# Decoder with linear attention, cross attention and experts: value products moved under the log products, first loads and split places rearranged

### What does this kernel compute?

```python
for i in range(6):                                  # linear attention and MLP
    xn = layernorm(x, ln1_w[i], ln1_b[i])
    q, k, v = heads8(xn @ wq[i]), heads8(xn @ wk[i]), heads8(xn @ wv[i])
    context = einsum('bhnd,bhne->bhde', softmax(k, axis=-2), v)
    x = merge(einsum('bhnd,bhde->bhne', softmax(q, -1), context)) @ wo[i] + bo[i] + x
    hdn = layernorm(x, ln2_w[i], ln2_b[i]) @ w1[i]  # 512 wide
    x = where(hdn >= 0, hdn, 0.01 * hdn) @ w2[i] + x
x = layernorm(x0 + x)
qp = x @ Wq.T                                       # cross attention, 16 heads
idx = argmax(qp @ ctx.T, -1)                        # one of 64 context rows a token
mk, mv = split(ctx[idx] @ Wkv.T)
x = layernorm(x + merge(softmax(heads16(qp) @ mk.T / sqrt(8)) @ mv) @ Wc.T)
# 32 experts (8 used a token, from 4 of 8 groups) and a shared one, 64 wide
x = layernorm(x + sum_e w[e] * (silu(x @ Wg[e].T) * (x @ Wu[e].T)) @ Wd[e].T + shared(x))
```

### What was edited?

In the cross stage the last three value products of a group are issued in the next turn, one after each of that turn's first three log products; the probabilities get two more buffers. The transposes of the sums go into a bank of their own (7) and come after the fourth log product. The scores come ahead of the second halves of the first four logits, the projection goes from before the value products to behind the third. VectorE and ScalarE follow in their orders: `inverse` after all maxima, the search before the product with the inverses, the keys before the residual, and the key blocks before the copies of the first half. In the attention stage the split of the next layer's weights goes from the front of a turn to its back on ScalarE and behind `stats2` on VectorE. The load of x has three pieces in place of two, and the bias is scaled later in the first turn. `DOWN_LAG` is 3 in both kernels.

```diff
-PROBS = 6
+PROBS = 8
+TAIL = 3
+PROJECT_AT = 2
@@ first loads, SyncE
-            sp.dma_start(X[:, GT:TILES, :], x_tok[:, GT:TILES, :]).then_inc(x_rest, 16)
+            sp.dma_start(X[:, GT:2 * GT, :], x_tok[:, GT:2 * GT, :]).then_inc(x_second, 16)
+            sp.dma_start(X[:, 2 * GT:TILES, :], x_tok[:, 2 * GT:TILES, :]).then_inc(x_rest, 16)
@@ attention turn, ScalarE
-                if split_layer(i):
-                    split(split_layer(i))
                 if n3.real:
                     leak(n3, 0)
...
+                if split_layer(i):
+                    split(split_layer(i))
                 if (i + 1).real:
...
                     scaled(i + 1, y, turn_a, 0, s_t1, s_y1, y1_hi, s_y1hi)
@@ cross turn, ScalarE
-                if (i - 2).real and not is_group(i - 2, last_group):
-                    cross_widen(i - 2)
...
                     cross_queries_out(i)
+                if (i - 2).real and not is_group(i - 2, last_group):
+                    cross_widen(i - 2)
+                if i.real:
                     cross_queries_high(i)
...
+                if i.real:
+                    cross_blocks(i)
                 if n.real:
                     cross_weights_out(n, 0)
-                if i.real:
-                    cross_blocks(i)
@@ attention turn, VectorE (first turn, then every turn)
+                    dve.wait_ge(x_second, 16)
+                if i.reg is None and i.off == 1:
                     dve.wait_ge(x_rest, 32)
-                    dve.tensor_scalar(bo_rows[:], bo_rows[:], 1.0 / HEADS, None, ALU.mult).then_inc(s_bo, 1)
                 if (i + 1).real:
                     stats1(i + 1)
-                if split_layer(i):
-                    split_low(split_layer(i))
...
                     stats2(n1)
+                if split_layer(i):
+                    split_low(split_layer(i))
...
+                if i.reg is None and i.off == 0:
+                    dve.wait_ge(x_rest, 32)
+                    dve.tensor_scalar(bo_rows[:], bo_rows[:], 1.0 / HEADS, None, ALU.mult).then_inc(s_bo, 1)
@@ cross turn, VectorE
                         head_max(n1, t)
-                        if t == 1 and n2.real:
-                            inverse(n2)
...
-                if (i + 1).real:
-                    cross_stats(i + 1)
+                if n2.real:
+                    inverse(n2)
...
+                if (i + 1).real:
+                    cross_stats(i + 1)
+                if i.real:
+                    cross_find(i)
+                    cross_one_hot(i)
                 if n2.real:
                     dve.wait_ge(cx["rect"], n2.done())
+                    dve.tensor_tensor(xo_t[:], den_ps(), xo_raw[:], ALU.mult).then_inc(cx["xo"], 1)
+                if i.real:
+                    cross_chosen(i)
+                    cross_keys_values(i)
                 if n2.real and not is_group(n2, last_group):
                     cross_residual(n2)
@@ cross turn, TensorE
                     log_max(n1, 0)
+                if n2.real:
+                    weighted(n2, XPAIRS - TAIL)
+                if n1.real:
                     log_max(n1, 1)
-                if n1.real and n2.real:
-                    turn_sums(n2)
+                if n2.real:
+                    weighted(n2, XPAIRS - TAIL + 1)
+                if n1.real:
+                    log_max(n1, 2)
+                if n2.real:
+                    weighted(n2, XPAIRS - TAIL + 2)
                 if i.real:
...
                     cross_turn_rows(i)
                 if n1.real:
-                    log_max(n1, 2)
                     log_max(n1, 3)
+                    if n2.real:
+                        turn_sums(n2)
...
+                if i.real:
+                    cross_scores(i)
+                if n1.real:
                     for p in range(4):
                         logits_t(n1, p, 1)
-                        if p == 0 and n2.real:
+                        if p == 1 and n2.real:
                             turn_inverses(n2)
-                if i.real:
-                    cross_scores(i)
...
-                if n2.real and not is_group(n2, last_group):
-                    if n1.real:
-                        pe.wait_ge(cx["hmaxs"], n1.done())
-                    cross_project(n2)
...
-                for p in range(XPAIRS):
+                for p in range(XPAIRS - TAIL):
                     if n1.real:
                         weighted(n1, p)
...
                     if i.real and p == MEMORY_AT:
                         cross_memory(i)
+                    if n2.real and not is_group(n2, last_group) and p == PROJECT_AT:
+                        if n1.real:
+                            pe.wait_ge(cx["hmaxs"], n1.done())
+                        cross_project(n2)
```

More of the change, by code:

```diff
@@ L91 @@
 DOWN_LAG = 3
-ROUTE_AT, WEIGHTS_AT = 4, 5
+ROUTE_AT = 4
 LAST_AT = 1
@@ L395, in decoder_kernel @@
         x_first, x_rest, x0_in, ln_in = sem("x_first"), sem("x_rest"), sem("x0_in"), sem("ln_in")
+        x_second = sem("x_second")
         wts_in = [sem("wts_in0"), sem("wts_in1")]
@@ L528, in proj_ps, with den_ps @@
             return bank[:, 7 if is_group(n, last_group) else 1, :].rearrange("p (t n) -> p t n", t=GT)
-        def den_ps(n):
-            return bank[:, 5 if is_group(n, last_group) else 1, :]
+        def den_ps():
+            return bank[:, 7, :]
         def misc_ps(n):
@@ L1382, in inverse @@
                 dve.wait_ge(cx["dent"], n.done())
-                turned = den_ps(n).rearrange("p (t h d) -> p t h d", t=GT, d=XD)
+                turned = den_ps().rearrange("p (t h d) -> p t h d", t=GT, d=XD)
                 dve.reciprocal(den_rec[:], turned[:, :, :, 0]).then_inc(cx["rden"], 1)
@@ L1413, in cross_dve @@
                     rows_low(first_group)
[L1414 to L1419, removed]
+                if (i + 1).real:
+                    cross_stats(i + 1)
                 if i.real:
                     cross_find(i)
+                    cross_one_hot(i)
+                if n2.real:
+                    dve.wait_ge(cx["rect"], n2.done())
+                    dve.tensor_tensor(xo_t[:], den_ps(), xo_raw[:], ALU.mult).then_inc(cx["xo"], 1)
                 if i.real:
-                    cross_one_hot(i)
+                    cross_chosen(i)
+                    cross_keys_values(i)
                 if n2.real and not is_group(n2, last_group):
@@ L1428, in cross_dve @@
                         route(first_group, step)
-                if i.real:
-                    cross_chosen(i)
-                    cross_keys_values(i)
             def route(n, step):
@@ L1770, in turn_sums @@
                 summed = fixed(pe, n.done(2))
-                read = fixed(pe, (n - 1).done()) if (n - 1).real and not is_group(n, last_group) else None
                 pe.wait_ge(ident_ok, 1)
                 pe.wait_ge(cx["den"], summed)
-                if read is not None:
-                    pe.wait_ge(cx["res"], read)
                 for t in range(GT):
-                    ins = pe.transpose(den_ps(n)[:, t * P:(t + 1) * P], xo_t[:, t * P:(t + 1) * P], ident[:])
+                    ins = pe.transpose(den_ps()[:, t * P:(t + 1) * P], xo_t[:, t * P:(t + 1) * P], ident[:])
                 ins.then_inc(cx["dent"], 1)
@@ L1785, in turn_inverses @@
                 for t in range(GT):
-                    ins = pe.transpose(den_ps(n)[:, t * P:(t + 1) * P], den_wide[:, t, :], ident[:])
+                    ins = pe.transpose(den_ps()[:, t * P:(t + 1) * P], den_wide[:, t, :], ident[:])
                 ins.then_inc(cx["rect"], 1)
@@ L1863, in cross_pe @@
                         cross_memory(i)
-                    if routes_first(i) and p == WEIGHTS_AT:
-                        expert_in(first_group, 2)
+                    if n2.real and not is_group(n2, last_group) and p == PROJECT_AT:
+                        if n1.real:
+                            pe.wait_ge(cx["hmaxs"], n1.done())
+                        cross_project(n2)
+                if routes_first(i):
+                    expert_in(first_group, 2)
             def expert_in(n, stage):
```

### Where does the old version spend its time?

The page is one execution under the profiler, slowest core; times in us unless marked ns, Lnnn a source line. Parts: engine busy times, 40 slices in busy tenths (PEclk is TensorE's granted clock), DMA queues, the critical chain, the costliest instruction groups (busy, mean ns, idle before and its releaser), DMA issues.

```text
span 1173.4 us, 22448 instructions
## 1 busy us (share of the span) xinstructions
PE 1104.4 (94%) x7000; PEld 967.0 (82%) x7000; DVE 857.8 (73%) x2561; ACT 695.9 (59%) x1302; POOL 755.1 (64%) x811
## 2 busy tenths in 40 slices
PE   4899999999999999999999699899899999999996
PEld 3699989998998999899998678788778788877884
DVE  3678787877788788888778666776467777777774
ACT  3566666666666666666666454455466666666653
POOL 4778777877787787788777134342155566656664
PEclk8999999999999999999999899999799999999998
DMA  8400010010000001000000111111033434333432
GB/s 239 107 2 1 1 28 2 1 28 3 1 2 28 2 1 28 2 1 1 1 2 1 28 43 39 27 41 41 1 124 116 119 108 130 117 119 108 129 112 61
DMA packets 43770, 57.05 MB, mean 49 GB/s; under 512 B 6856, under 2 KB 20112, under 8 KB 43664
## 3 DMA queue, kind: packets, MB, share of 16 engines
q1 hardware_dynamic: 43664, 55.74, 16.4%
HBM read 46.80 MB, written 2.62 MB: 42 GB/s over the span
## 4 chain that ended last, share of the span: by engine, by line
PE 78%; DVE 11%; issue 4%; POOL 2%; ACT 2%; DMA 1%; SPq 1%; POOLq 0%; DVEq 0%
PE bank L1690 14%; PE bank L1547 13%; PE bank L1549 12%; PE bank L1548 12%; PE bank L1542 5%; PE bank L1680 4%; PE bank L1764 4%; PE bank L1666 3%; DVE hmax L1377 2%; PE bank L1658 2%; DVE bank L1503 2%; PE bank L1711 2%; PE bank L1754 1%; POOL gated L863 1%; DMA bo_rows<-in_L_attn_bo 1%
## 5 line engine op out<-in xcount | busy, mean ns | idle before, releaser
L863 POOL TENSOR_TENSOR gated<-silu,spread 128x512 f32<-128x512 f32 x128 | 165.0, 1292 | 119.0 <-ACT silu L1119 93.5
L720 POOL TENSOR_TENSOR y_lo<-y,y_hi 128x512 fp32r<-128x512 f32 x96 | 122.5, 1276 | 117.4 <-ACT y_hi L915 117.4
L1690 PE MATMUL bank<-w,hid 128*128 128x128 f32 x1536 | 186.8, 275 | 2.0 <-DVE hid L1177 1.4
L1690 PEld LDWEIGHTS bank<-w,hid 128*128 128x128 f32 x1536 | 178.9, 192 | 3.4 <-DVE hid L1177 2.2
L922 ACT ACTIVATE leaky<-bank 128x512 f32<-128x512 f32 x192 | 114.7, 598 | 88.3 <-PE bank L1549 81.2
L1514 DVE TENSOR_TENSOR eh_lo<-bank,eh_hi 128x512 fp32r<-128x512 f32 x136 | 93.5, 688 | 66.6 <-ACT eh_hi L1109 66.1
L1177 DVE TENSOR_TENSOR hid<-bank,leaky 128x512 f32<-128x512 f32 x192 | 129.6, 679 | 2.2 <-ACT leaky L922 1.8
L913 ACT ACTIVATE y<-bank,ln_cols 128x512 f32<-128x512 f32 x96 | 75.2, 784 | 83.3 <-PE bank L1542 81.9
L1109 ACT ACTIVATE eh_hi<-bank 128x512 fp32r<-128x512 f32 x136 | 81.3, 598 | 72.5 <-DVE bank L1503 70.3
L1547 PE MATMUL bank<-y_hi,w_hi 128*128 128x512 f32 x240 | 104.6, 436 | 10.9 <-DVE hid L1177 4.8
L1119 ACT ACTIVATE silu<-bank 128x512 f32<-128x512 f32 x136 | 81.1, 596 | 40.8 <-PE bank L1549 39.2
(11 more groups left out here) (254 smaller groups left out, 3144.4 us busy)
## 6 DMA issues: line engine op xcount, KB each, us to landing
spread<-comb_rows SPq DMA_DIRECT2D x256, 128.0 KB, 2.9
q_stack<-qp_hi SPq DMA_DIRECT2D x64, 64.0 KB, 2.0
q_stack<-qp_lo SPq DMA_DIRECT2D x32, 64.0 KB, 2.0
out_x<-final SPq DMA_DIRECT2D x8, 256.0 KB, 2.8
w_in<-in_L_attn_w SPq DMA_DIRECT2D x6, 256.0 KB, 2.7
w<-in_L_attn_w SPq DMA_DIRECT2D x6, 256.0 KB, 3.4
ctx_rows<-in_ctx SPq DMA_DIRECT2D x1, 512.0 KB, 11.1
comb_rows<-comb_t SPq DMA_DIRECT2D x8, 64.0 KB, 1.6
```

The costliest lines, as they stand in the source:

```text
L720: pool.tensor_tensor(lo[:], y[:], hi[:].bitcast(F32), ALU.subtract).then_inc(s_lo, 1)
L863: pool.tensor_tensor(gated[:, at, :], silu[:, at, :], spread[:, p % SPREADS, :], ALU.mult).then_inc(mx["gated"], 1)
L1690: ins = pe.matmul(res_ps[:, t, :], hid[:, c, t * P:(t + 1) * P], w_2[par(n3)][:, c, :], start=(c == 0), stop=(c == FC - 1))
```

### How fast was the old version?

| | |
|---|---|
| median of 3 runs | 1173.27 us (1170.85 to 1177.8) |
| profiled execution | 1175.38 us, span 1173.4 us |
| mean granted clock of TensorE | 0.982 |
| busy: TensorE (PE), its weight loads | 94%, 82% |
| busy: VectorE, ScalarE, GpSimd | 73%, 59%, 64% |
| PE busy from 0 to 40 us | 19.44 us |
| PE busy from 40 to 700 us | 640.21 us |
| PE busy from 700 to 860 us | 142.54 us |
| PE busy from 860 to 1173 us | 302.24 us |
| share of PE in the chain that ended last | 78% (VectorE 11%) |

### Did it help?

The edit saved 1.5% of the run time.

The changed kernel takes 1155.53 us (median of 4 runs, 1155.22 to 1156.74), the kernel before beside it 1175.17 us (4 runs, 1170.85 to 1177.8): a ratio of 0.9851, 95% interval 0.9816 to 0.9887. Beside the experiments the kernel before took 1173.64 us (28 runs, 1167.74 to 1178.35). Where the text takes a difference to the changed kernel, it is from that: 18.1 us. The profiled execution took 1155.69 us, its span is 1154.0 us, the mean granted clock 0.987.

A forecast was written before the change was run, and what follows sets the result against it. The prediction took TensorE to bound the three stages, so only its idle time and what feeds it count. From 1173.3 us it took 6 (cross stage), 3 (attention) and 2.5 (start) to 1161.8, said as 1162 us, range 1152 to 1170.

The forecast's parts named there:

- Cross stage, a net 1.0 us a turn: Cross stage: the tail fills TensorE's idle time, net gain about 1.0 us in each of some six turns, 6 us.
- The idle time: Cross stage: TensorE idle under the log products, waiting for VectorE's reductions, estimated at 2.7 us a turn.
- 2.6 us of products: Cross stage: a tail of three value products, at 0.87 us per pair of heads on TensorE, is 2.6 us.
- some tenths: Cross stage: the sums' transposes now wait some tenths of a us for ScalarE's copies.
- about 0.6 us of a new wait for the keys: Cross stage: making the next keys takes 5.6 us, TensorE has about 5.0 us left to cover it.
- 5.0 were forecast: Cross stage: TensorE's work left after the memory products, four pairs, one logits step and the projection, about 5.0 us.
- About six turns: Cross stage: the net gain of about 1.0 us comes in each of some six turns, 6 us.
- Attention stage, 3 us: Attention: weight splits no longer sit ahead of the leaky products; of 4.8 us of TensorE waits, 3 us come back.
- the rest: Attention: what is not won back of the 4.8 us of waits goes to the new split places.
- Start, 2.5 us: Start: with the second group loaded separately, nearly all of TensorE's 2.81 us wait for the exponentials goes, 2.5 us.
- The way to a slower kernel: Cross stage: key chain grows 2 us beyond allowance in seven turns, ending about 1176 us; slower by over 0.5%: 0.06.

### Why was the prediction right in its direction and range, and short in its size?

The forecast was 1162 us, in a range of 1152 to 1170; measured were 1155.53 us. It summed three gains, 6 us in the cross stage, 3 in the attention stage, 2.5 at the start, 11.5 in all; measured against 28 runs of the kernel before (1173.64 us) the gain is 18.1 us.

**The main cause** is the one that was forecast: in the cross stage TensorE waited for VectorE's maxima behind the log products (10.7 us of waits before, 2.1 after), and value products now fill that time. A full turn went from 21.72 to 19.99 us. With the whole cross-stage part taken out of the changed kernel, the new first loads and split places kept, the time is 1168.76 us, so this part gives 13.2 us and the other two together 5.2 (the kernel before beside that run took 1173.94 us). Of the 13.2 us the tail, the last three value products of a group issued in the next turn, gives 5.7: with them back in their own turn the changed kernel takes 1161.23 us. The other 7.5 come with the new orders of the engines, and a second cause that was not forecast has a part in them, falls of TensorE's clock in the cross stage of the kernel before. With products that compute nothing put into TensorE's idle stretches there, the median falls by 4.6 us (by the interval of the ratio 2.2 to 7.6) and the spread from 10.7 to 2.9 us. This is what the falls cost the kernel before, and it is no term to be added to the others, as the same falls go when idle time goes.

How much stands without the falls can be estimated from executions with the same mean granted clock over the whole kernel, 0.989 to 0.991: the kernel before takes 1170.6 us there (mean of 12), with the new split places 1166.7, with the new first loads besides 1163.5, with the whole change but for the tail 1161.0, and the changed kernel 1155.3 (means of 2 each). That is 15.3 us, of which 3.8 are the split places, 3.2 the first loads, 2.5 the new orders of the cross stage and 5.7 the tail; the rest of the 18.1 us goes with the clock. With two runs each these are rough.

**Cross stage, a net 1.0 us a turn: the size was off.** A turn got 1.7 us shorter. The idle time was put at 2.7 us a turn; the profile has 2.0 us before (21.72 us with 19.69 busy) and 0.8 after (19.99 with 19.16). The sum did not follow from its own terms either: 2.6 us of products, less 0.6, less some tenths, is about 1.6 and not 1.0. The step that failed is "about 0.6 us of a new wait for the keys": in the full turns the first log product follows its queue without one, and only in the turn behind the fill does it wait, 0.67 us. The estimate took the chain from the memory products to the finished key blocks as it stood, 5.6 us; after the change it took 4.1 us (715.75 to 719.81), while TensorE reached the next log product 4.6 us after the memory products, where 5.0 were forecast. With the old chain this would have been a wait of about 1.0 us, an estimate from these numbers.

Two new orders shorten the chain, and it takes both. VectorE makes the keys ahead of the residual, so GpSimd's work on the residual no longer runs beside it, and two small operations, a multiplication and an addition, that had taken 0.97 and 0.87 us, ending with a GpSimd instruction, took 0.16 and 0.29 us. And ScalarE makes the key blocks ahead of its copies of the first half. VectorE's order alone, in the kernel before, gave a ratio of 0.9999 (0.9978 to 1.0021): VectorE was done 1.5 us sooner, but the key blocks still stood behind ScalarE's copies and ended 5.56 us after the memory products, as before. ScalarE's order alone was not run; by the trace before it could gain hardly 0.1 us, since ScalarE took up at 754.15 us what VectorE had ready at 754.08. That the shorter chain is what lets the tail pay is argued from the traces and was not run apart. The page of the Trainium skill, "GPSIMD Engine Reference" (Key points), says that GpSimd shares its SBUF interfaces with VectorE, with contention for VectorE instructions that have two SBUF inputs; both slow operations are of that kind, and the trace agrees. The wait of the sums' transposes for ScalarE, "some tenths", came: 0.46 us.

**The end of the stage was left out of the sum.** "About six turns" was right, with one shorter turn ahead of them, but the deferred tail costs at the end: from the last group's first log product to the first expert's weighting it is 34.9 us after the change, 30.7 us without the tail, and 29.9 us in an execution of the old turns in which the clock hardly fell (that with only the keys put ahead of the residual). The wait for the expert weights rose from 1.3 to 5.7 us; without the tail it is 3.1, so more than half of the rise comes with the tail, whose three pairs of products stand behind the wait, and the rest with the new orders. Of the 11.9 us that the fill turn and six full turns give against that execution, 5.1 were handed back here, which leaves 6.8 (181.4 to 174.6 us). That this lies near the 6 us of the forecast is luck: a gain put too small in each turn and a cost left out nearly cancel.

**The clock was left out as well.** The forecast used the granted clock for nothing. The profile of the kernel before has it at 0.87, 0.96 and 0.80 in the first 20 us, the next 46 us and the last 34 us of its cross stage, means between the levels of 2.4 and 1.2 GHz; the first of them stands behind a wait of 5.5 us for a transfer. In the middle one, one turn took 23.0 us (711.39 to 734.40) beside others of 21.7, and its products ran at about half their speed right behind the two waits for the maxima, 0.81 and 0.71 us; this could have been read beforehand. After the change the clock is at 1.00 through all full turns, 680 to 800 us, and only behind the long waits at both ends lower, 0.84 and 0.90. Two executions with the same old turns differed by 5.4 us in the cross stage (186.8 and 181.4 us). The Trainium skill, "TensorE: Matmul & The Clock Gate" (Part 1), tells of a hardware block that gates the array's clock by how busy TensorE has been, and that the same kernel meets it differently from run to run; the run with TensorE kept busy and the spreads agree.

**Attention stage, 3 us: too small.** The two traces have 5.5 us; over all traces the stage took 638.8 to 640.1 us with the old split places (3 traces, from the products of the second turn to the first log product) and 633.9 to 635.1 with the new ones (4); the trace with extra transposes ahead of the log products is left out. The step that failed is that "the rest" would go to the new split places: the waits for the leaky products fell from 4.8 to 1.3 us with no new wait in their place. VectorE's split took up to 1.92 us at the front of a turn beside GpSimd's centring and held up the leaky products and the key maxima; behind the statistics of the turn it took at most 1.34 us. Yet this part alone showed 2.0 us in the median (ratio 0.9974, 0.9947 to 1.0002). The clock accounts for the difference: its runs had a mean granted clock of 0.983 in the median, those of the kernel before 0.987, and at the same clock it is 3.8 us faster, at 0.989 to 0.991 (means of 2 and 12 runs) as at 0.979 to 0.982 (4 and 18). Why it met more falls was not settled.

**Start, 2.5 us: the number came out, not the way to it.** The products of the next turn come 2.4 us earlier, 0.24 of it from an earlier arrival of the first parameters. The forecast had the wait of 2.81 us for the exponentials go nearly whole. It went, but the wait of the next products for theirs rose from 0.69 to 2.08 us, so the two together fell by 1.4; another 0.8 came from these products, which took 1.29 us in place of 2.08. It also depends on the pair of traces: those products come at 26.8 to 28.4 us in five traces with the old loads and at 25.9 to 26.6 in three with the new ones, so in the mean the gain is 1.8 us.

**The way to a slower kernel**, a key chain grown by 2 us more than allowed for, did not come: the chain shrank.

What stays open: without the tail the changed kernel takes 1161.23 us, with the whole cross part taken back 1168.76 us, though their turns, 21.5 and 21.7 us, hardly differ and both wait for the maxima as often. At the same clock 2.5 of these 7.5 us are left, by two runs each. The new orders seem to spare falls of the clock without filling much idle time; which of them does was not tried.

### What carries over to other kernels?

Filling a bottleneck engine's waits with work deferred from the turn before pays by what the turn really shortens, so count the last turn too, in which nothing hides the deferred work. Follow the chain that loses its cover to its last step: a shorter step gives nothing while another engine's order holds the next one back. Before summing waits, look whether the granted clock is below 1.00 in the stage and whether equal turns have equal lengths: if not, a change that removes idle time can gain more than the waits show, as it did here. Judge such a change by medians of many runs, or by runs with the same mean clock: two single profiles with the same turns differed by 5.4 us in one stage.

### What did the runs show of the hardware?

- Work that nothing reads made a kernel faster: 144 extra transposes on TensorE took the median from 1173.94 to 1169.35 us by holding the granted clock at 1.00 in the cross stage.
- The fall of the clock inside a turn came at one place in all four turns of 23.0 us (one in the kernel before, two with the cross part taken back, one with the split places alone): behind two waits of about 0.8 and 0.7 us, 1.4 us apart. Most turns with the same waits had no fall.
- A 128x4 multiplication on VectorE with two SBUF inputs took 0.97 us beside a GpSimd 128x512 instruction, ending with it, and 0.16 us without; a 128x896 subtraction 1.92 us beside GpSimd and 1.06 us where little of it ran beside GpSimd.
